# Placement of early key and value pieces and of weight splits in a stack of four cross-attention blocks

## The chip, the cores and the metric

The kernel runs on the 8 cores of one Trainium2 chip, each with 8 of the 64 sequences and no exchange between cores. The metric is the device time of the slowest core in microseconds, median of several runs.

## The reference

Float32 throughout. `x` and the context are (64, 64, 256), that is 512 tokens a core.

```python
x = L0(x, ctx)            # attention, 16 heads of 16; context normalised; tanh(gate) * out added to x
x = L1(x, ctx)            # attention, 16 heads of 16, then an MLP 256 -> 1024 -> 256 with gelu
x = L2(x, ctx)            # attention between the 64 "channels" of a sequence, width 256
x = L3(x, ctx, ctx)       # twice: attention with 16 heads of 128 and one learned key and value, then an MLP

def _cross_attention(q_in, kv_in, ...):                 # in L3
    qh = (q_in @ wq + bq).reshape(b, q_len, H, K)
    kh = (kv_in @ wk + bk).reshape(b, t, H, K)
    vh = (kv_in @ wv + bv).reshape(b, t, H, K)
    ...
    weights = softmax(einsum('bqhk,bthk->bhqt', qh, kh) / scale)
    return einsum('bhqt,bthk->bqhk', weights, vh).reshape(b, q_len, H * K) @ wo + bo
```

## The kernel before

The stages are narrow (L0 and L1, 22 slots), mlp0 (steps 0 to 9), channel (L2, slots 0 to 10), wide0 and wide1 (L3), mlp1. A float32 weight block is split into a high part (a rounded copy, by ScalarE) and a low part (the rest, by VectorE for the "chain" blocks of the projections, by GpSimd for the "kv" blocks of L3's keys and values), and each product is three passes. L3's keys and values depend on the context alone, so they are computed early, in pieces between the other stages' matmuls: unit u has pieces 4u and 4u+1 (keys, read out of PSUM by ScalarE) and 4u+2 and 4u+3 (values, read by VectorE). Early pieces share one PSUM bank, so a piece waits until the one before it has been read. Tables name the slot at which each engine does its part of a piece or of a split; every engine works in program order, and semaphores tie them.

Of the kernel before, what the change touches and what calls it, by code (L numbers as in the profile page):

```python
# [114 lines left out]
def at_place(layer, step):  # L115
    place = (layer, step) if layer else step
    assert place in PLACES
    return place


def place_pieces(first, layer, steps):
    for i, step in enumerate(steps):
        FILL.setdefault(at_place(layer, step), []).append(first + i)


def place_splits(kind, first, layer, steps, low_steps=None):
    for i, step in enumerate(steps):
        SPLIT.setdefault(at_place(layer, step), []).append((kind, first + i))
    for i, step in enumerate(low_steps or steps):
        LOW.setdefault(at_place(layer, step), []).append((kind, first + i))  # L130


place_pieces(0, "narrow", [6, 8, 9, 10, 11, 12, 13, 16, 18, 19, 20, 21])
place_pieces(12, "mlp0", [9])
place_pieces(13, "channel", [1, 1, 2, 3, 5, 6, 7])
place_pieces(20, "wide0", ["turn", "turn", "late", 0, *range(3, 26), 26])
place_pieces(48, "wide1", ["turn", "turn", "late", "last", 2, 3, 5, 6, 8, 9, 11, 12, 15, 17, 21, 22])
place_splits("kv", 0, "narrow", [1, 8, 13])
place_splits("kv", 3, "mlp0", [3, 9])
place_splits("kv", 5, "channel", [8])  # L140
place_splits("kv", 6, "wide0", [0, 3, 7, 11, 15, 19, 23, 26])
place_splits("kv", 14, "wide1", [0, 6])
place_splits("chain", 0, None, ["start", "start"])
place_splits("chain", 2, "narrow", [2, 4, 7, 13, 20], [4, 5, 9, 18, 21])
place_splits("chain", 7, "mlp0", [2, 6, 6])
place_splits("chain", 10, "channel", [9])
place_splits("chain", 11, "wide0", [0, 3, 9, 12, 15, 18, 21])
place_splits("chain", 18, "wide1", [0, 1, 3, 9, 12, 15, 18, 21])
place_splits("chain", 26, "mlp1", ["turn", 0])
# [1839 lines left out]
```

## Time and profile before

| | before |
|---|---|
| time, median of 3 runs | 415.8 us (415.76 to 416.28) |
| the profiled execution's time | 416.86 us |
| its span, slowest core (all: 411.2 to 415.1) | 415.1 us |
| TensorE matmul busy | 371.8 us, 90% |
| VectorE busy | 258.6 us, 62% |
| ScalarE busy | 229.1 us, 55% |
| GpSimd busy | 136.7 us, 33% |
| 34 to 50 us (narrow): PE, DVE, ACT, POOL busy of 16 us | 12.57, 12.75, 12.57, 5.54 us |
| 76 to 95 us (narrow): the same of 19 us | 13.70, 15.86, 11.20, 12.89 us |
| 108 to 135 us (mlp0): the same of 27 us | 26.95, 18.38, 19.63, 6.79 us |
| 150 to 165 us (channel): the same of 15 us | 13.13, 8.86, 9.82, 0.69 us |

PE is TensorE, DVE VectorE, ACT ScalarE, POOL GpSimd. Busy time in a stretch is read against its length; an engine below it waits for another, and the chain of waits names the one that came last.

### The profile page before, as it was taken

What the parts mean: (1) busy time and instruction counts of PE and PEld (TensorE: products, weight loads), DVE (VectorE), ACT (ScalarE), POOL (GpSimd) and SP (SyncE); (2) the same over time, 40 slices, a digit from 0 to 9 for tenths busy, and PEclk for the clock granted to TensorE, in tenths of its full rate; (3) what the DMA queues carried; (4) which work ended last, traced back from release to release, by engine and by line L of the source; (5) the groups of instructions that cost most, each with busy time, mean ns of one, the idle gap of its engine ahead of it and who ended that gap; (6) DMA issues with size and microseconds to landing.
All of it is one profiled execution on the core that took longest, in us unless ns stands there. A gap on an engine that the chain in (4) does not pass through costs nothing.

```text
span 415.1 us, 10447 instructions; the slowest of 8 cores (411.2 to 415.1 us)
## 1 busy us (share of the span) xinstructions
PE 371.8 (90%) x4270; PEld 323.3 (78%) x4270; DVE 258.6 (62%) x529; ACT 229.1 (55%) x432; POOL 136.7 (33%) x185
## 2 busy tenths in 40 slices
PE   6787878768999888889999999999899999999897
PEld 5775766658899655668988989898579898789797
DVE  6869697797957566646544456437475456664742
ACT  2596733645687465657274374645464554734662
POOL 2384241743041401427442351435173301210300
PEclk9889998998999999999999999999999999999999
DMA  8746131121113310413321303312231011111001
GB/s 199 211 122 217 54 108 45 28 77 52 53 51 114 99 44 0 150 53 130 128 78 52 128 2 134 122 53 77 77 105 52 2 52 52 53 54 52 0 2 51
DMA packets 9999, 32.51 MB, mean 78 GB/s; under 512 B 1440, under 2 KB 3168, under 8 KB 9952
## 3 DMA queue, kind: packets, MB, share of 16 engines
q1 hardware_dynamic: 9952, 31.85, 24.2%
q8 instruction: 34, 0.56, 0.6%
q14 instruction: 13, 0.11, 0.1%
HBM read 30.27 MB, written 0.52 MB: 74 GB/s over the span
## 4 chain that ended last, share of the span: by engine, by line
PE 60%; DVE 18%; issue 8%; ACT 7%; POOL 3%; DMA 2%; SPq 0%; POOLq 0%; ACTq 0%; DVEq 0%
PE bank L495 32%; PE bank L915 8%; PE bank L741 6%; PE bank L868 4%; PE bank L895 3%; DVE inv_heads L1461 2%; DVE x_norm L1388 2%; DMA columns<-in_columns 2%; PE bank L881 1%; POOL rstd L1758 1%; DVE stats L1373 1%; ACT spare_heads L1259 1%; POOL probs L1803 1%; PE bank L798 1%; ACT chain_hi L1032 1%
## 5 line engine op out<-in xcount | busy, mean ns | idle before, releaser
L1825 POOL TENSOR_TENSOR probs_wide<-exp_wide,inv_sum 128x256 f32<-128x256 f32 x32 | 20.6, 645 | 93.3 <-DVE inv_sum L1634 93.3
L1345 DVE TENSOR_TENSOR chain_lo<-chain_raw,chain_hi 128x1024 fp32r<-128x1024 f32 x28 | 36.8, 1316 | 14.3 <-ACT chain_hi L1032 14.2
L1781 POOL TENSOR_TENSOR kv_lo<-kv_raw,kv_hi 128x256 fp32r<-128x256 f32 x44 | 35.5, 838 | 28.5 <-ACT kv_hi L1038 28.5
L495 PE MATMUL bank<-xT_hi,chain_hi 128*128 128x256 f32 (+1 forms) x148 | 39.8, 351 | 3.0 <-ACT q_wide L1237 2.5
L495 PE MATMUL bank<-xT_lo,chain_hi 128*128 128x256 f32 (+1 forms) x148 | 37.1, 333 | 1.1 <-DVE xT_lo L1402 0.9
L495 PE MATMUL bank<-xT_hi,chain_lo 128*128 128x256 f32 (+1 forms) x148 | 36.6, 329 | 0.0
L1622 DVE TENSOR_REDUCE row_max<-bank 128x4 f32<-128x260 f32 x32 | 13.3, 414 | 37.4 <-PE bank L868 37.4
L1237 ACT ACTIVATE q_wide<-bank,columns 128x512 f32<-128x512 f32 x32 | 22.0, 687 | 25.5 <-PE bank L495 24.0
L1758 POOL TENSOR_TENSOR rstd<-rstd,minus_half 128x2 f32<-128x2 f32 x14 | 10.2, 728 | 74.4 <-DVE rstd L1381 74.4
L495 PE MATMUL bank<-kv_hi,cT_hi 128*128 128x256 f32 x128 | 27.3, 295 | 7.1 <-DVE late_store L1359 2.9
L1032 ACT ACTIVATE chain_hi<-chain_raw 128x1024 fp32r<-128x1024 f32 x28 | 29.4, 1049 | 6.9 <-DMA chain_raw<-in_chain 6.4
L1243 ACT ACTIVATE exp_wide<-exp_wide 128x260 f32<-128x260 f32 x32 | 13.5, 421 | 32.0 <-DVE exp_wide L1625 31.7
L495 PEld LDWEIGHTS bank<-xT_hi,chain_hi 128*128 128x128 f32 x148 | 23.6, 193 | 6.6 <-issue 5.3
L495 PEld LDWEIGHTS bank<-xT_lo,chain_hi 128*128 128x128 f32 x148 | 25.0, 191 | 4.6 <-DVE xT_lo L1402 1.9
L1803 POOL TENSOR_TENSOR probs<-probs,row_max 128x512 f32<-128x512 f32 x16 | 18.3, 1148 | 31.0 <-DVE row_max L1454 30.9
L495 PEld LDWEIGHTS bank<-kv_hi,cT_hi 128*128 128x128 f32 x128 | 20.0, 189 | 10.2 <-DVE late_store L1359 3.8
L495 PEld LDWEIGHTS bank<-xT_hi,chain_lo 128*128 128x128 f32 x148 | 25.2, 191 | 2.6
L495 PE MATMUL bank<-kv_hi,cT_lo 128*128 128x256 f32 x128 | 25.7, 282 | 0.0
L495 PE MATMUL bank<-kv_lo,cT_hi 128*128 128x256 f32 x128 | 25.7, 282 | 0.0
L1641 DVE SCALAR_TENSOR_TENSOR head_lo<-bank,columns,head_hi 128x256 fp32r<-128x256 f32 x52 | 21.6, 477 | 6.2 <-ACT head_hi L1259 5.6
L495 PE MATMUL bank<-cT_hi,kv_hi 128*128 128x512 f32 x64 | 21.5, 417 | 1.6 <-DVE early_store L1359 1.6
L1049 ACT ACTIVATE early_store<-bank,columns 128x512 f32<-128x512 f32 x18 | 12.3, 685 | 18.0 <-PE bank L495 18.0
(192 smaller groups left out, 1013.7 us busy)
## 6 DMA issues: line engine op xcount, KB each, us to landing
chain_raw<-in_chain SPq DMA_DIRECT2D x28, 512.0 KB, 3.8
kv_raw<-in_kv SPq DMA_DIRECT2D x11, 768.0 KB, 4.4
contexts<-in_kv SPq DMA_DIRECT2D x5, 768.0 KB, 4.4
v_there<-v_here SPq DMA_DIRECT2D x8, 128.0 KB, 3.0
rows<-in_rows SPq DMA_DIRECT2D x1, 640.0 KB, 8.1
contexts<-in_ctx SPq DMA_DIRECT2D x2, 256.0 KB, 2.9
x_norm<-in_xT SPq DMA_DIRECT2D x1, 512.0 KB, 8.3
early_store<-in_ctxT SPq DMA_DIRECT2D x1, 512.0 KB, 10.6
```

The lines of the kernel that those rows point to most:

```text
L495: mm = pe.matmul(to, stationary(left, k), moving(right, k), start=(n == 0 and k == 0), stop=(n == len(parts) - 1 and k == depth - 1))
L741: mm = pe.matmul(bank[:, first:first + D], left[:, at % HIDDEN_DEPTH, i * HALF + t * P:i * HALF + (t + 1) * P], right[:, (2 * j + i) % 4, ...
L868: mm = pe.matmul(score_banks[0][HALVES[t % 2], at:at + KEYS], q_wide[:, h % 2, t * P + j * SEQ:t * P + (j + 1) * SEQ], key_store(u)[:, h % ...
L915: mm = pe.matmul(wide_out_banks[s][:, u * D:(u + 1) * D], left[:, t * P:(t + 1) * P], right[:, h % 4, :], start=(h == 0 and u == 0 and k = ...
L1032: nc.scalar.activation(chain_hi[:, b % CHAIN_SLOTS, :], chain_raw[:, b % CHAIN_RAW, :], ACT.Identity).then_inc(chain_high, 1)
L1237: nc.scalar.activation(q_wide[:, h % 2, :], front[0][:, :], ACT.Identity, bias=col(f"bq_w{i}", h)).then_inc(front_read[0], 1)
L1345: nc.vector.tensor_tensor(chain_lo[:, at, :], chain_raw[:, b % CHAIN_RAW, :], chain_hi[:, at, :].bitcast(F32), ALU.subtract).then_inc(chai ...
L1641: last = nc.vector.scalar_tensor_tensor(out=of_sequence(low, j), in0=bank.rearrange("p (t n) -> p t n", n=SEQ), scalar=col(f"bias_v_w{i}", ...
L1758: nc.gpsimd.tensor_tensor(rstd[:, part], rstd[:, part], minus_half[:, 0:1].broadcast_to([P, HALF_TILES]), ALU.pow).then_inc(rstd_done, 1)
L1781: last = nc.gpsimd.tensor_tensor(kv_lo[:, at, part], raw_of(u)[:, part], kv_hi[:, at, part].bitcast(F32), ALU.subtract)
L1803: nc.gpsimd.tensor_tensor(probs[:, at, :, :], probs[:, at, :, :], top, ALU.subtract).then_inc(shifted, 1)
L1825: nc.gpsimd.tensor_tensor(probs_wide[:, h % 2, :, :], exp_wide[:, h % 2, :, 0:SEQ], inv, ALU.mult).then_inc(w_normed, 1)
```

## The change

Only places in the tables change. `place_pieces(first, stage, slots)` puts pieces `first`, `first + 1`, ... at the slots listed; `place_splits(kind, first, stage, high slots, low slots)` does so for blocks, with the low slots equal to the high ones where only one list is given. Loads of later blocks follow the low parts, so they move too.

```diff
-place_pieces(0, "narrow", [6, 8, 9, 10, 11, 12, 13, 16, 18, 19, 20, 21])
-place_pieces(12, "mlp0", [9])
-place_pieces(13, "channel", [1, 1, 2, 3, 5, 6, 7])
+place_pieces(0, "narrow", [8, 8, 9, 10, 11, 12, 13, 16, 18, 19, 20, 21])
+place_pieces(12, "mlp0", [8])
+place_pieces(13, "channel", [0, 1, 1, 3, 5, 7, 9])
-place_splits("kv", 0, "narrow", [1, 8, 13])
-place_splits("kv", 3, "mlp0", [3, 9])
-place_splits("kv", 5, "channel", [8])
+place_splits("kv", 0, "narrow", [5, 8, 15], [6, 9, 15])
+place_splits("kv", 3, "mlp0", [2, 9])
+place_splits("kv", 5, "channel", [5])
-place_splits("chain", 2, "narrow", [2, 4, 7, 13, 20], [4, 5, 9, 18, 21])
-place_splits("chain", 7, "mlp0", [2, 6, 6])
-place_splits("chain", 10, "channel", [9])
+place_splits("chain", 2, "narrow", [2, 4, 8, 11, 18], [3, 7, 9, 18, 21])
+place_splits("chain", 7, "mlp0", [1, 6, 7], [2, 8, 8])
+place_splits("chain", 10, "channel", [9])
```

## Rows read from the trace of the kernel before

**Rows 1.** Chain of waits, channel stage: start us, us, engine, tile, line.

```profile
156.11 0.59 ACT late_store L1049
156.69 0.04 issue
156.74 1.69 PE bank L495 x12
158.42 1.11 PE bank L798 x8
```

**Rows 2.** Chain of waits, narrow stage, slots 13 and 14.

```profile
77.79 0.95 ACT kv_hi L1038
...
79.58 0.84 ACT qT L1079 x2
```

**Rows 3.** Timeline, narrow stage, GpSimd and TensorE: start us, us, engine, line, operation.

```profile
42.84 1.04 POOL L1803 TENSOR_TENSOR probs<-probs,row_max 128x512 f32<-128x512 f32 x1 [2.81 <-DVE row_max L1454]
...
44.32 0.72 PE L495 MATMUL bank<-cT_hi,kv_hi 128*128 128x512 f32 x2
...
52.68 2.90 POOL L1781 TENSOR_TENSOR kv_lo<-kv_raw,kv_hi 128x256 fp32r<-128x256 f32 x4
```

## The prediction

> TensorE bounds the MLP stage, so the blocks moved there should bring nothing. In the narrow and channel stages it is a chain of short steps through VectorE, ScalarE, GpSimd and TensorE, each engine working in program order. No work is added or removed; only what stands ahead of what changes.
>
> The largest term is in the channel stage. Ahead of the last scores TensorE runs a value piece (1.69 us), which waits until ScalarE has read the key piece before it out of the shared bank [rows 1]. That piece goes one slot later, so the scores can start near 156.1 instead of 158.42, when the exponents that they wait for are done. Of these 2.3 us a part goes back, because a kv high part, 0.95 us in another slot [rows 2], now stands ahead of a ScalarE eviction that the attention needs. I count 1.7 us gained.
>
> In slot 13 of the narrow stage that kv high part, and the chain part behind it, leave the place ahead of the query read at 79.58, which feeds scores [rows 2]. The queries themselves end shortly before, so I count 0.5 us gained.
>
> In slot 8 there is a loss. The first key piece now waits for its low part, which starts only behind the subtraction at 42.84, perhaps a microsecond earlier than that, and takes 2.90 us; TensorE could start the piece near 45.7, where it now starts one at 44.32 [rows 3]. An eviction off slot 6 gives part back: 0.5 us lost.
>
> The sum is 415.8 - 1.7 - 0.5 + 0.5 = 414.1 us. The strongest way to a slower kernel: the low part holds TensorE by the full 1.4 us, two pieces in slot 8 also push the turn of x1 by about 1.5 us, and the channel gain shrinks to 1.5 us, which gives 416.7 us with the slot-13 gain lost. I expect 414.1 us, between 412.2 and 416.2; faster 0.66, same 0.18, slower 0.16.

## The result

The changed kernel takes 408.86 us (median of 4 runs, 408.26 to 411.54) against 415.78 us: ratio 0.9842, 95% interval 0.9813 to 0.9872. That is 6.6 us faster by the ratio (the medians differ by 6.9 us), where 1.7 us was forecast and 412.2 us was the lower end of the range.

The page of the changed kernel begins so (busy us, share of the span, instructions):

```profile
span 406.6 us, 10447 instructions; the slowest of 8 cores (404.5 to 406.6 us)
## 1 busy us (share of the span) xinstructions
PE 366.6 (90%) x4270; PEld 320.1 (79%) x4270; DVE 255.2 (63%) x529; ACT 228.4 (56%) x432; POOL 137.0 (34%) x185
```

The same number of instructions runs, in 8.5 us less span on the slowest core. But the two slowest cores did not have the same granted clock, as the view of cores tells (span, mean granted TensorE clock). Before:

```profile
core 1: 411.2 us, clock 0.992
core 2: 415.1 us, clock 0.984
...
core 4: 411.6 us, clock 0.992
```

After:

```profile
core 1: 404.5 us, clock 0.996
...
core 3: 405.9 us, clock 0.992
core 4: 406.6 us, clock 0.992
```

Every core of these two runs has stretches at 1.2 GHz in place of 2.4 ("low-clock stretches"), and a core with more of them has, as a rule, a longer span; the metric takes the slowest core. So two measures are used below: the ratio of times, and the median span of cores whose mean clock is 0.991 or 0.992 ("at equal clock"). Slow runs, in which the cores of one die had a mean clock of 0.92 or less, are left out of both. At equal clock the change gives 5.3 us: 411.5 us (127 cores) to 406.2 us (17 cores).

The lines of the changed kernel that answer to [rows 1] are in its slowest core's timelines (start us, us, engine, line, operation, and in brackets the idle time before and its releaser), TensorE and ScalarE in the channel stage:

```profile
149.48 1.14 PE L798 MATMUL bank<-channel_key,channel_query 64*128 64x256 f32 x8 [0.21 <-ACT channel_probs L1206]
...
151.40 1.08 PE L819 MATMUL bank<-channel_probsT,channel_value 128*64 128x256 f32 x8 [0.78 <-ACT channel_probsT L1214]
...
149.79 1.06 ACT L1038 ACTIVATE kv_hi<-kv_raw 128x1024 fp32r<-128x1024 f32 x1
150.74 0.60 ACT L1214 ACTIVATE channel_probsT<-bank 128x512 f32<-128x512 f32 x1
```

The value piece no longer stands ahead of the last scores (L798). A key piece does, from 147.20 us, but the scores wait only for exponents, 0.21 us. The kv high part (1.06 us) now delays the eviction behind it, and the attention (L819) waits 0.78 us.

To [rows 2] answers ScalarE's timeline, where the query read waits for TensorE alone:

```profile
73.17 0.84 ACT L1079 ACTIVATE qT<-bank,columns 128x256 f32<-128x256 f32 x2 [1.21 <-PE bank L495]
```

To [rows 3] answer GpSimd and TensorE on the same core:

```profile
35.83 1.04 POOL L1803 TENSOR_TENSOR probs<-probs,row_max 128x512 f32<-128x512 f32 x1 [2.55 <-DVE row_max L1454]
36.84 2.84 POOL L1781 TENSOR_TENSOR kv_lo<-kv_raw,kv_hi 128x256 fp32r<-128x256 f32 x4
...
40.46 1.04 POOL L1803 TENSOR_TENSOR probs<-probs,row_max 128x512 f32<-128x512 f32 x1
...
40.27 0.71 PE L495 MATMUL bank<-cT_hi,kv_hi 128*128 128x512 f32 x2
```

The low part runs in slot 5, ahead of the subtraction of slot 6 (40.46), and is done at 39.68 (36.84 + 2.84); the first piece starts at 40.27 straight behind the matmul before it. The stall that was forecast does not exist.

### The profile page after: what moved, and what is told of

It is laid out like the page before. It is cut to its first block, busy times and chain, and to the rows that moved or that the text cites. A ratio compares the mean times of both kernels' runs of the same rounds, so it can differ in the third digit from the quotient of the medians.

```text
span 406.6 us, 10447 instructions; the slowest of 8 cores (404.5 to 406.6 us)
## 1 busy us (share of the span) xinstructions
PE 366.6 (90%) x4270; PEld 320.1 (79%) x4270; DVE 255.2 (63%) x529; ACT 228.4 (56%) x432; POOL 137.0 (34%) x185
## 4 chain that ended last, share of the span: by engine, by line
PE 63%; DVE 14%; ACT 9%; issue 8%; POOL 3%; DMA 2%; SPq 0%; POOLq 0%; ACTq 0%; DVEq 0%
PE bank L495 33%; PE bank L915 9%; PE bank L741 6%; PE bank L868 4%; PE bank L895 3%; DMA chain_raw<-in_chain 2%; DVE inv_heads L1461 2%; DVE x_norm L1388 2%; PE bank L881 2%; ACT chain_hi L1032 1%; POOL rstd L1758 1%; DVE stats L1373 1%; ACT probsT L1123 1%; DVE spare_heads L1641 1%; ACT q_wide L1237 1%
## 5 line engine op out<-in xcount | busy, mean ns | idle before, releaser
L1781 POOL TENSOR_TENSOR kv_lo<-kv_raw,kv_hi 128x256 fp32r<-128x256 f32 x44 | 36.6, 863 | 39.4 <-ACT kv_hi L1038 39.4
L1803 POOL TENSOR_TENSOR probs<-probs,row_max 128x512 f32<-128x512 f32 x16 | 17.3, 1092 | 23.9 <-DVE row_max L1454 23.9
```

Source lines behind the costliest of these rows:

```text
L1781: last = nc.gpsimd.tensor_tensor(kv_lo[:, at, part], raw_of(u)[:, part], kv_hi[:, at, part].bitcast(F32), ALU.subtract)
L1803: nc.gpsimd.tensor_tensor(probs[:, at, :, :], probs[:, at, :, :], top, ALU.subtract).then_inc(shifted, 1)
```

## What held slots 5 to 8 before

On core 1 of the kernel before, which had no low-clock stretch between 20 and 55 us, VectorE's timeline shows this in slots 5 to 7:

```profile
37.92 0.59 DVE L1439 COPY v_block<-v_there 64x256 f32<-64x256 f32 x2 [1.58 <-DMA v_there<-v_here]
38.54 1.23 DVE L1345 TENSOR_TENSOR chain_lo<-chain_raw,chain_hi 128x1024 fp32r<-128x1024 f32 x1
...
41.01 1.75 DVE L1461 RECIPROCAL inv_heads<-bank 128x256 f32<-128x256 f32 x1
42.79 0.42 DVE L1463 TENSOR_TENSOR heads<-bank,inv_heads 128x256 f32<-128x256 f32 x1
```

and the load queue and ScalarE this:

```profile
29.56 0.33 SPq L424 DMA_DIRECT2D kv_raw<-in_kv  x1
29.94 1.09 SPq L433 DMA_DIRECT2D v_there<-v_here  x2
...
41.02 0.68 ACT L1049 ACTIVATE early_store<-bank,columns 128x512 f32<-128x512 f32 x1
41.59 1.48 ACT L1093 ACTIVATE k_block<-bank,bk_block,columns 128x256 f32<-128x256 f32 x3
43.25 0.63 ACT L1134 ACTIVATE headT_hi<-heads 128x512 fp32r<-128x512 f32 x1 [0.17 <-DVE heads L1463]
```

Two branches meet in headT_hi. VectorE's: a 768 KB load goes out just ahead of the exchange of values (v_there, between the two halves of the partitions), VectorE waits for that exchange, then makes the low part of a weight block, and only then comes to the heads. ScalarE's: it evicts the first key piece (early_store) and the blocks behind it, and is free at 43.07. On this core they end 0.17 us apart. On core 6 too VectorE comes last, by 0.61 us; on the other six ScalarE does, by 0.3 to 0.7 us. So little can be gained where only one is shortened. The experiments were made on this.

## The experiments

Each edit is against the kernel before unless it says otherwise. Ratios are to the kernel before on the same chip.

| kernel | ratio (95% interval) | span at equal clock, us (cores) |
|---|---|---|
| before | 1 | 411.5 (127) |
| changed kernel | 0.9842 (0.9813 to 0.9872) | 406.2 (17) |
| first unit alone | 0.9973 (0.9952 to 0.9995) | 410.4 (8) |
| one load's order alone | 0.9990 (0.9976 to 1.0005) | 411.5 (36) |
| narrow weight blocks alone | 0.9978 (0.9967 to 0.9989) | 411.4 (30) |
| channel stage alone | 0.9952 (0.9930 to 0.9973) | 409.5 (18) |
| first unit and weight blocks | 0.9945 (0.9925 to 0.9966) | 408.4 (9) |
| first unit and one low part | 0.9906 (0.9887 to 0.9924) | 409.1 (13) |
| first unit, third unit, weight blocks | 0.9907 (0.9877 to 0.9936) | 407.7 (19) |
| changed kernel, third unit back | 0.9894 (0.9850 to 0.9938) | 406.6 (7) |

**The first unit alone**

```diff
-place_pieces(0, "narrow", [6, 8, 9, ...
+place_pieces(0, "narrow", [8, 8, 9, ...
-place_splits("kv", 0, "narrow", [1, 8, 13])
+place_splits("kv", 0, "narrow", [5, 8, 13], [6, 8, 13])
```

> The kernel before with only the first key and value unit moved: its high part from narrow slot 1 to 5, the load behind it from slot 1 to 6, its first piece from slot 6 to 8. Theory 1: the first unit in slots 1 to 6 is what held the narrow stage, through three things at once: its low part on GpSimd ran beside VectorE steps and lengthened them (a value copy 1.36 us against 0.58 after the change), the next unit's load stood ahead of the value exchange on the load queue (VectorE waited 1.58 us for it on an otherwise undisturbed core), and its first piece delayed the attention matmuls behind it. Then this run takes 412.5 to 413.5 us. Rival, weight blocks: what counts is the low part of the weight block that left slot 5 (1.2 us on VectorE) and the high parts that left slots 7 and 13; then this run stays at 415 us or above.

It gave 1.1 us by both measures, between the two theories: theory 1 wanted 2.3 us or more, the rival 0.8 us or less. On core 4 the second attention matmuls start 5.94 us behind the first, in place of 8.04, but then ScalarE stands and waits for VectorE:

```profile
35.90 1.36 DVE L1439 COPY v_block<-v_there 64x256 f32<-64x256 f32 x2
37.28 1.64 DVE L1345 TENSOR_TENSOR chain_lo<-chain_raw,chain_hi 128x1024 fp32r<-128x1024 f32 x1
...
42.40 0.63 ACT L1134 ACTIVATE headT_hi<-heads 128x512 fp32r<-128x512 f32 x1 [1.61 <-DVE heads L1463]
```

The wait for the exchange is gone, but the weight block's low part is still ahead of the heads, and lasts 1.64 us beside GpSimd in place of 1.23.

**One load's order alone**

```diff
-place_splits("kv", 0, "narrow", [1, 8, 13])
+place_splits("kv", 0, "narrow", [1, 8, 13], [3, 8, 13])
```

> The kernel before with one load alone moved: the load of the second key and value unit is issued at narrow slot 3, behind the value exchange of slot 2, in place of slot 1. If the wait for the value exchange (1.58 us on an undisturbed core) is by itself the cause, 414.2 us. Theory 1 holds that two chains are nearly even there, VectorE behind the exchange and ScalarE and TensorE behind the first piece: in the trace of before the ScalarE step that joins them would start at 43.07 instead of 43.25 us, so that this gives back only 0.2 us: 415.3 to 415.7 us. The weight block theory expects 415.8 us.

No difference that can be measured, though the 1.58 us wait is gone: on core 1, from ScalarE's timeline,

```profile
40.26 0.68 ACT L1049 ACTIVATE early_store<-bank,columns 128x512 f32<-128x512 f32 x1
40.83 1.48 ACT L1093 ACTIVATE k_block<-bank,bk_block,columns 128x256 f32<-128x256 f32 x3
42.18 0.65 ACT L1134 ACTIVATE headT_hi<-heads 128x512 fp32r<-128x512 f32 x1
```

headT_hi follows ScalarE's own work without a gap. A wait that the profile names as 1.58 us was worth nothing by itself: on core 4 the time from the first to the third attention matmuls is 13.89 us, as before.

**The narrow weight blocks alone**

```diff
-place_splits("chain", 2, "narrow", [2, 4, 7, 13, 20], [4, 5, 9, 18, 21])
+place_splits("chain", 2, "narrow", [2, 4, 8, 11, 18], [3, 7, 9, 18, 21])
```

> The kernel before with only the weight blocks of the narrow stage moved: high parts to slots 2, 4, 8, 11, 18, low parts to 3, 7, 9, 18, 21. Rival, weight blocks: 413 us or below, since 1.2 us leaves VectorE in slot 5 and 0.9 us leaves ScalarE ahead of the queries in slot 14. Theory 1: the value exchange still lands at 37.9 us and the first piece still stands in slot 6, so only slot 14 gains, 0.3 to 0.6 us: 415.2 to 415.5 us.

0.9 us by the ratio, 0.1 us at equal clock, far from the rival's 2.8 us. Here it is VectorE that waits for ScalarE (core 6), and the stretch up to slot 8 is no shorter (14.18 us, table below):

```profile
44.08 1.03 DVE L1474 TENSOR_TENSOR headT_lo<-heads,headT_hi 128x512 fp32r<-128x512 f32 x1 [0.64 <-ACT headT_hi L1134]
```

**The channel stage alone**

```diff
-place_pieces(13, "channel", [1, 1, 2, 3, 5, 6, 7])
+place_pieces(13, "channel", [0, 1, 1, 3, 5, 7, 9])
-place_splits("kv", 5, "channel", [8])
+place_splits("kv", 5, "channel", [5])
```

> The kernel before with only the channel stage changed: pieces 13 to 19 at slots 0, 1, 1, 3, 5, 7, 9 and the split of the sixth unit at slot 5. Both theories expect the last scores 2 us earlier, the start of the wide stage 1.7 to 2.0 us earlier, and nothing lost after it: 413.8 to 414.1 us. If the wide stage gave the gain back, 415.5 us.

2.0 us by both measures: as expected, and kept to the end.

**The first unit and the weight blocks together**, the two edits above in one kernel.

> The kernel before with both narrow moves together: the first key and value unit (high part to slot 5, the load behind it to slot 6, first piece to slot 8) and the weight blocks of the narrow stage (high parts to 2, 4, 8, 11, 18, low parts to 3, 7, 9, 18, 21). Alone they gave 0.27% and 0.22%. Theory 2, two branches that meet: the high part of the first heads waits for VectorE (the low part of a weight block in slot 5) and for ScalarE (the first piece and what hangs on it); with the unit alone ScalarE then stood 1.6 us waiting for VectorE, with the weights alone VectorE stood 0.6 us waiting for ScalarE. Together they give clearly more than the sum: 411.5 to 412.5 us beside 416.4, ratio 0.988 to 0.991. Rival, independent gains: the sum, 0.49%, ratio 0.995, 414.4 us.

The ratio missed theory 2's range and is the sum of the two. At equal clock it is not: 3.1 us, where the parts give 1.1 and 0.1. Its slowest core had a clock of 0.977 on average, the lowest of all kernels here, which would hide the rest. What the stage itself does is read between two fixed points of TensorE, on cores without a low-clock stretch between them: the first and the third attention matmuls of the narrow stage (slots 4 and 8), and the scores of slot 15.

| | slot 4 to 8, us | slot 4 to 15, us |
|---|---|---|
| before, core 4 | 44.21 - 30.32 = 13.89 | 76.80 - 30.32 = 46.48 |
| first unit, core 4 | 43.57 - 30.41 = 13.16 | 76.02 - 30.41 = 45.61 |
| weight blocks, core 6 | 44.59 - 30.41 = 14.18 | 76.59 - 30.41 = 46.18 |
| both, core 3 | 41.59 - 30.11 = 11.48 | 73.43 - 30.11 = 43.32 |
| first unit and one low part, core 4 | 41.92 - 30.32 = 11.60 | 74.36 - 30.32 = 44.04 |
| changed kernel, core 1 | 41.35 - 29.91 = 11.44 | 73.19 - 29.91 = 43.28 |

Apart they give 0.9 and 0.3 us up to slot 15, together 3.2. TensorE's lines for this, first of the kernel before (core 4), then of the kernel with both (core 3), then of the changed kernel (core 1):

```profile
30.32 0.65 PE L646 MATMUL bank<-probsT,v_block 128*32 128x64 f32 x32 [0.65 <-ACT probsT L1123]
...
44.21 0.65 PE L646 MATMUL bank<-probsT,v_block 128*32 128x64 f32 x32 [0.72 <-ACT probsT L1123]
...
76.80 1.09 PE L615 MATMUL bank<-k_block,qT 64*64 64x256 f32 x16 [1.08 <-ACT qT L1079]
```

```profile
30.11 0.65 PE L646 MATMUL bank<-probsT,v_block 128*32 128x64 f32 x32 [0.65 <-ACT probsT L1123]
...
41.59 0.65 PE L646 MATMUL bank<-probsT,v_block 128*32 128x64 f32 x32 [0.34 <-ACT probsT L1123]
```

```profile
29.91 0.65 PE L646 MATMUL bank<-probsT,v_block 128*32 128x64 f32 x32 [0.65 <-ACT probsT L1123]
...
41.35 0.65 PE L646 MATMUL bank<-probsT,v_block 128*32 128x64 f32 x32 [0.34 <-ACT probsT L1123]
...
73.19 1.09 PE L615 MATMUL bank<-k_block,qT 64*64 64x256 f32 x16 [0.49 <-ACT qT L1079]
```

**The first unit and one low part**: the first edit, and of the weight blocks only this.

```diff
-place_splits("chain", 2, "narrow", [2, 4, 7, 13, 20], [4, 5, 9, 18, 21])
+place_splits("chain", 2, "narrow", [2, 4, 7, 13, 20], [4, 7, 9, 18, 21])
```

> The kernel before with the first unit moved as above and, of the weight blocks, only the low part of the fourth block moved from slot 5 to slot 7 on VectorE (1.2 us alone, 1.64 us beside GpSimd). Theory 2: this one instruction is what the second branch lacked, so the wait of 1.6 us before the heads' high part goes and the ratio is 0.991 to 0.994, 412.7 to 413.9 us; what is then missing against both moves together is slot 14, 0.6 us. Rival, that the other weight blocks (slot 7 to 8, 13 to 11, 4 to 3) matter as much: 0.9973, as with the unit alone, 415.3 us.

At equal clock it gave 2.4 us, within theory 2's 1.9 to 3.1. The ratio, 0.9906, is just past its range and better than with both edits, but its runs had a higher clock (0.986 on average on the core with the lowest, against 0.977); in the table above both edits do more. One 1.2 us instruction on VectorE, moved by two slots, is the partner that the first unit lacked. On core 4 ScalarE waits for nothing:

```profile
40.75 0.63 ACT L1134 ACTIVATE headT_hi<-heads 128x512 fp32r<-128x512 f32 x1
```

Of the 0.7 us that are missing at slot 15 against both edits, 0.6 are slot 14's, where TensorE still waits 1.08 us for the queries.

**The third unit.** First the changed kernel with it put back, then the two narrow edits with it added:

```diff
# against the changed kernel
-place_splits("kv", 0, "narrow", [5, 8, 15], [6, 9, 15])
+place_splits("kv", 0, "narrow", [5, 8, 13], [6, 9, 13])
# against the kernel with the first unit and the weight blocks
-place_splits("kv", 0, "narrow", [5, 8, 13], [6, 8, 13])
+place_splits("kv", 0, "narrow", [5, 8, 15], [6, 9, 15])
```

> The changed kernel with the third key and value unit's split put back from narrow slot 15 to slot 13. In the changed kernel's trace the idle time of TensorE late in the narrow stage is split in 0.92 and 1.45 us, where the kernels with the unit in slot 13 show one of 2.98 us, and a stretch at half clock follows it on most cores there. Theory 3, the third unit: its place accounts for what the first unit, the weight blocks and the channel stage leave of the gain, 0.5 us at equal clock and the lower clock of the slowest core; this run takes 410.5 to 411.5 us, ratio 0.986 to 0.989, with the mean clock near 0.988 in place of 0.992. Rival, chance: the clock of the slowest core differs between runs whatever the kernel, and the time is that of the changed kernel plus at most 0.5 us, 409 to 409.5 us.

> The kernel before with the first unit, the third unit's split to slot 15 and the narrow weight blocks moved; the MLP and channel stages as before. Theory 3: 0.5 us at equal clock under the run without the third unit (414.0 us, mean clock 0.988), and fewer stretches at half clock, so 411 to 412 us and a mean clock near 0.992. Rival, chance: 413 to 414 us, with a mean clock near 0.988.

Both fall on theory 3's side. With the third unit put back the time, 411.4 us, lies in its range and the ratio, 0.9894, just past it; with it added the time, 412.3 us, is just past its 412 and under the rival's 413. At equal clock the third unit is worth 0.4 us in the first pair (406.6 and 406.2) and 0.7 in the second (408.4 and 407.7), as theory 3 said. From the scores of slot 15 to the first matmul of the MLP's second layer, on cores without a low-clock stretch there, it is 0.4 us in both: 31.77 us without it in either pair, 31.32 and 31.36 with it. The clock points its way, but less firmly: the mean clock is 0.988 without and 0.992 with it in the first pair, as expected, 0.988 and 0.990 in the second, and the slowest cores' clock rose from 0.980 to 0.9875 in the first pair, and only from 0.977 to 0.981 in the second. The intervals of the ratios overlap in both pairs. TensorE's idle time late in the narrow stage does change. With both edits and the third unit in slot 13 (core 3):

```profile
86.43 1.08 PE L646 MATMUL bank<-probsT,v_block 128*32 128x64 f32 x32 [2.98 <-ACT probsT L1123]
```

In the changed kernel (core 3):

```profile
83.56 0.66 PE L624 MATMUL bank<-ident,probs 128*128 128x128 f32 x4 [0.89 <-ACT probs L1117]
...
85.67 1.08 PE L646 MATMUL bank<-probsT,v_block 128*32 128x64 f32 x32 [1.45 <-ACT probsT L1123]
```

One idle time of 2.98 us became two, 2.34 us in all. On both of these cores the attention matmuls behind it run at 1.2 GHz (1.08 us, against 0.65 at 2.4); cores where the clock did not fall there are more frequent in the profiled run of the changed kernel (3 of 8 against 1 of 8), but not the rule, and with the third unit put back the changed kernel kept 2.4 GHz behind the same idle time of 2.98 us on core 4.

## Why the prediction was wrong

The direction and the largest named term were right; the size was not, 6.6 us against 1.7, because the main gain was in a place where a loss was forecast.

- **The channel stage, 1.7 us gained: right.** It was said that the last scores need no longer wait for a value piece and the eviction before it, and that a kv high part would take some of it back. From the third of the four score steps to the second transposition of the next stage's input (x3) the kernel before took 169.59 - 147.75 = 21.84 us on a core at clock 0.992 and the changed one 164.03 - 143.93 = 20.10 us: 1.74 us. The last scores came 2.1 us earlier (2.3 were forecast), and 0.4 us of it went back (0.6 were). With the channel stage changed alone the kernel took 0.9952 of the time before, 2.0 us less. The lines of the kernel before (core 4), then of the changed one (core 3):

```profile
147.75 1.13 PE L798 MATMUL bank<-channel_key,channel_query 64*128 64x256 f32 x8
...
154.62 1.13 PE L798 MATMUL bank<-channel_key,channel_query 64*128 64x256 f32 x8
...
169.59 0.66 PE L479 MATMUL bank<-ident,x_norm 128*128 128x128 f32 x4 [0.92 <-DVE x_norm L1388]
```

```profile
143.93 1.14 PE L798 MATMUL bank<-channel_key,channel_query 64*128 64x256 f32 x8
148.70 1.13 PE L798 MATMUL bank<-channel_key,channel_query 64*128 64x256 f32 x8 [0.20 <-ACT channel_probs L1206]
...
164.03 0.66 PE L479 MATMUL bank<-ident,x_norm 128*128 128x128 f32 x4 [0.91 <-DVE x_norm L1388]
```

- **The queries of slot 14, 0.5 us gained: right in size, half right in cause.** TensorE's wait ahead of the scores fell from 1.08 to 0.49 us. It was put down to a kv high part and a weight block's high part leaving ScalarE ahead of the query read. With only the narrow stage's weight blocks moved, and the kv high part still in its place, the wait was 0.49 us too: the kv high part brought none of it.
- **The MLP stage, nothing: nearly right.** It was not changed alone, but the traces tell: from the first matmul of the MLP's second layer to the third of the channel stage's four score steps every core took 37.8 us before and 38.0 us after, so 0.2 us was lost.
- **Slot 8, 0.5 us lost: wrong, and this is the main cause of the miss.** The step that failed is "the first key piece now waits for its low part, which starts only behind the subtraction". GpSimd makes a kv low part in the slot of the *high* list; the low list governs only the next load. So it ran in slot 5, from 36.84 to 39.68 us, and no piece waited for it. And of what left slots 1 to 6 the step counted only one eviction; the weight block's low part that left slot 5 and the load that left slot 1 were put at nothing. From the first to the third attention matmuls (slots 4 to 8) the time went from 13.89 to 11.44 us, and by slot 15 the gain was 3.2 us, of which slot 14 has 0.6.
- **The way to a slower kernel is summed wrongly.** With the gain of the queries lost its terms give 415.8 + 1.4 + 1.5 - 1.5 = 417.2 us, not 416.7.

The main cause of the measured outcome is that two nearly even branches into one ScalarE instruction, the high part of the heads, were shortened at once. VectorE's branch lost the low part of a weight block (1.2 us) and a wait (1.58 us on one core) for an exchange of values between the two halves of the partitions, issued behind a 768 KB load; ScalarE's and TensorE's branch lost the first key piece (three pairs of matmuls) and its eviction. With the first key and value unit moved alone the kernel gained 1.1 us, with the weight blocks alone 0.1 us, with both 3.1 us, all at equal clock, that is, as medians of cores with a mean granted clock of 0.991 or 0.992. With the first unit and that one low part alone it gained 2.4 us.

- **What the prediction left out:** the split of the third key and value unit, two slots later, is worth 0.4 us. Where it stood two slots earlier, a GpSimd subtraction started 0.16 us behind a VectorE copy of values, and the copy took 1.36 us; in the changed kernel GpSimd is still busy with the split and starts the subtraction 0.61 us behind the copy, which takes 0.90 us.
- **The sum, and the clock.** Read stage by stage on cores without a low-clock stretch in them (at 1.2 GHz in place of 2.4), the change gives 3.2 + 0.4 - 0.2 + 1.7 = 5.1 us; at equal clock the whole gives 5.3. The other 1.3 of the 6.6 us is left to the clock, of which the prediction says nothing: the lowest mean clock of a core was 0.981 on average over the runs before and 0.9875 after. Part of this seems to belong to the change. Of the 32 profiled cores of the four kernels in which the first unit was not moved, 13 had a low-clock stretch between 52 and 68 us, which cost 0.9 us where it was read; of the 40 profiled cores of the five kernels with the first unit and the weight block's low part moved, none had one between 36 and 80 us. Part looks like luck: between 24 and 36 us none of the changed kernel's eight profiled cores had one, but three of eight did with the third unit put back, though nothing differs before slot 13. With 3 or 4 runs a kernel, how the 1.3 us divides stays open.

## What to carry to other kernels

Where a step waits for two engines, look at how long the one that did not come last was still busy: a wait of 1.58 us was worth nothing while the other branch ended 0.17 us earlier, and two moves that gave 1.1 and 0.1 us alone gave 3.1 together. Read in the code which list places which engine's work before costing a move, and count what leaves the old slots as carefully as what crowds the new one. On a metric that takes the slowest core, compare cores at the same granted clock, or the clock of one core passes for the effect of a change.

## What the runs showed of the hardware

Some VectorE steps stretch when GpSimd works beside them: the low part of a weight block took 1.23 us alone; 1.64 us with the first unit moved alone, where a kv low part ran on GpSimd from 37.06 to 40.89 us; and 2.06 us in the changed kernel, where a GpSimd subtraction of the narrow stage ran beside its first half (41.12 to 42.54 us, the low part from 41.55 us). The Trainium skill says in "SBUF — State Buffer", section "Who interferes with whom", that a VectorE instruction with two SBUF inputs contends with a GpSimd instruction that reads SBUF; the low part is made with two such inputs, and these lines agree.

A small transfer can pay for a large one issued ahead of it on the same queue: in the kernel before, the 128 KB exchanges issued just behind the 768 KB load landed 5.2 to 7.9 us after their issue, on all eight cores. With that load alone moved behind them they landed after 2.2 to 2.5 us.

Stretches at 1.2 GHz in place of 2.4 move a core by as much as the whole channel gain: over the runs of the kernel before, cores at a mean clock of 0.996 spanned 410.1 us (median) and cores at 0.983 spanned 413.3 us. One of them late in the narrow stage has this price: from the scores of slot 15 to the first matmul of the MLP's second layer, core 1 of the kernel before stayed at 2.4 GHz and took 31.8 us; the seven other cores, each with one such stretch, took 33.0 to 33.3 us.
